# Expert weights loaded between the attention's last stores, and a new order at the end of the cross stage

## The chip, the cores and the metric

One core of one Trainium2 chip runs the kernel. The metric is the device time of one launch in microseconds.

## The reference, cut to what matters

A decoder layer on 64 x 64 tokens of width 256: strided local attention, cross attention to 64 context rows, and a mixture of experts with a shared part.

```python
x = x + _L0_attn_ref(_layernorm(x), wq, wk, wv, wo, g)                 # 8 keys per token, stride 8, 16 heads
x = x + _L0_xattn_ref(_layernorm(x), W_qkv, W_o, ..., ctx, ctx, 54)    # the 54 best of 64 context rows
x = x + _L0_ffn_ref(_layernorm(x), gate_w, gate_b, w1_shared, ..., w3_routed)

def _L0_ffn_ref(x, ...):
    scores = sigmoid(einsum('ed,btd->bte', gate_w, x)) + gate_b        # 16 experts
    weights, indices = top_k(scores, 4)
    weights = weights / weights.sum(-1, keepdims=True)
    shared_out = silu(x @ w1_shared) * (x @ w3_shared) @ w2_shared     # 176 hidden columns
    h3 = silu((x @ w1_routed[e]) * (x @ w3_routed[e]))                 # for every chosen expert e
    routed_out = sum over e of weights[e] * (h3 @ w2_routed[e])
    return shared_out + routed_out
```

## The kernel before

The front phase runs attention on 16 pairs of 128-token tiles and then the cross stage on 8 groups of 512 tokens; a hand-written order interleaves the last pairs with the first groups. The attention's result goes to DRAM (`x_scratch`) and is read back group by group. For each group the cross stage computes the cross attention, the gate and the shared expert, chooses four experts a token, and GpSimd scatters the normalised rows by 16 indirect DMAs, two in flight at most, to a slot list per expert in DRAM (`xs_scratch`). When all have landed, a barrier ends the phase, and the expert phase works through 143 tiles of 128 slots: load, transpose, three products per layer with fp32 split into two fp32r halves, and a scatter-add to the output. The expert weights (8 transfers of w13, 4 of w2) are issued by SyncE in the first six turns of its loop over groups; ScalarE and the vector engine split w13 into halves (`w13_hi`, and the rest in `w13`) at the end of the front phase, and w2 in the first 16 steps of the expert phase. `w13_hi` and `w2_hi` hold buffers of the cross stage until then.

Of the kernel before, what the change touches and what calls it, by code (L numbers as in the profile page):

```python
# [22 lines left out]
P = 128  # L23
# [9 lines left out]
GT = 4  # L33
# [19 lines left out]
PIECES = 12  # L53

# [8 lines left out]
class Flow:  # L63
# [11 lines left out]
    def wait(self, eng, n, j=None):  # L75

        v = (n + self.lead) * self.per + (self.per if j is None else j)
        if not (isinstance(v, int) and v <= self.lead * self.per):
# [3 lines left out]
AttentionPart = namedtuple("AttentionPart", "run store start ops first_rows_stored rows_stored keys_read products_read "  # L82
                           "queries_read sums_read turned_read added")


def attention_part(nc, t, cross, banks, sb, sem, flow):
# [7 lines left out]
    v_sb, ot, xh = sb("v_sb", [P, 2, KR, D]), sb("ot", [P, 2, 2, DC, P]), sb("xh", [P, 2, D])  # L94
# [4 lines left out]
    k_sb, prod = sb("k_sb", [P, 2, KR, D]), sb("prod", [P, 2, WIN, H, DH + 1])  # L99
# [345 lines left out]
    def rows_stored(eng):  # L445

        for j in range(WIN, PAIRS):
            eng.wait_ge(s_st[j], 16)

# [94 lines left out]
    def start_tensor(eng):  # L544
# [10 lines left out]
        first_rows_stored, rows_stored, keys_read, products_read, queries_read, sums_read, turned_read, added)  # L555


class TileTable:
# [66 lines left out]
    def on_tensor(self, nc, eng, tri, ones, bank, side):  # L625
        eng.wait_ge(self.s_v, self.TILES)
        nc.tensor.matmul(bank[0:NE, 0:1], tri[0:NE, 0:NE], self.total[:, 0:1], start=True, stop=True).then_inc(self.s_p, 1)
        eng.wait_ge(self.s_v, self.PAST)
        nc.tensor.matmul(bank[0:1, 0:N_TILES], self.weight[:, 1:2], self.past[:, :], start=True, stop=True)
        nc.tensor.matmul(bank[0:1, N_TILES:2 * N_TILES], ones[0:NE, :], self.past[:, :], start=True,  # L630
                         stop=True).then_inc(self.s_p, 1)
        eng.wait_ge(self.s_v, self.REACH)
        sums = side[0:1, 0:N_TILES]
        nc.tensor.matmul(sums, self.step[:, 0:1], self.inside[:, :], start=True, stop=False)
        for g in range(NG):
            last = nc.tensor.matmul(sums, self.step[:, g + 1:g + 2], self.reach[:, g, :], start=False, stop=g == NG - 1)
        last.then_inc(self.s_p, 1)
# [54 lines left out]
CrossPart = namedtuple("CrossPart", "run ops sync_turn finish load_x1 load_ct table_load")  # L692


def cross_part(nc, t, keep, R, sb, sem, flow, att):
# [13 lines left out]
    xh2 = late[:, 0:G].rearrange("p (t d) -> p t d", t=GT)  # L709
    x2 = late[:, G:(1 + NX2) * G].rearrange("p (g t d) -> p g t d", g=NX2, t=GT)  # L710
    xt3 = late[:, (1 + NX2) * G:(1 + NX2 + NX3) * G].rearrange("p (g c n) -> p g c n", g=NX3, c=DC)
    rows = sb("rows", [P, NROW, GT, ROW])
# [9 lines left out]
    rden = sb("rdenb", [P, GT])  # L722
    th = sb("th", [P, GTOK])
# [75 lines left out]
    def xh2_free(eng, n):  # L799
        f["tA"].wait(eng, n - 1)  # L800
        if n == 0:
            att.first_rows_stored(eng)

    def row_free(eng, n):
        if n >= NROW:
            rows_landed(eng, n - NROW)
# [175 lines left out]
    def x2_(eng, n):  # L982

        f["pm"].wait(eng, n)
        f["x2"].wait(eng, n - 1)
        f["rd"].sig(nc.vector.reciprocal(rden[:, :], den[:, :]))
        f["y"].wait(eng, n)
        f["rd"].wait(eng, n)
        f["xhC"].wait(eng, n - NX2)
        f_out[n % NX2].wait(eng, n // NX2 - 1)  # L990
        for k in range(GT):
            last = nc.vector.scalar_tensor_tensor(x2[:, n % NX2, k, :], R[4 + k // 2][:, (k % 2) * D:(k % 2 + 1) * D],
                                                  rden[:, k:k + 1], x1[:, n % NX1, k, :], ALU.mult, ALU.add)
        f["x2"].sig(last)
# [10 lines left out]
    def t_c_ev(eng, n):  # L1005

        f["tC"].wait(eng, n)
        f["sh"].wait(eng, n - NX3)
        for ch in range(DC):
            f["tC_ev"].sig(nc.scalar.activation(xt3[:, n % NX3, ch, :], R[6 + ch][:, :], ACT.Copy))  # L1010
# [5 lines left out]
    def rest_mm(eng, n):  # L1016

        f["tC_ev"].wait(eng, n)
        for ch in range(DC):
            last = nc.tensor.matmul(R[6][:, :], wrest[:, ch, :], xt3[:, n % NX3, ch, :], start=ch == 0, stop=ch == DC - 1)  # L1020
        f["lg"].sig(last)
# [115 lines left out]
    def sh_mm(eng, n):  # L1137

        f["tC_ev"].wait(eng, n)
        f["xf"].wait(eng, 2 * (n - 1) + 1)  # L1140
        if n == 0:
            att.turned_read(eng)
            att.added(eng)
        for bank, w in ((2, w1s), (3, w3s)):
            for ch in range(DC):
                last = nc.tensor.matmul(R[bank][:, :], w[:, ch, :], xt3[:, n % NX3, ch, :], start=ch == 0, stop=ch == DC - 1)
        f["sh"].sig(last)
# [66 lines left out]
    def load_weights(eng, k):  # L1214

        s_w = keep["s_w"]
        if k < 2 * DC * 2:
            ch, e = k % DC, slice(k // DC * NE // 4, (k // DC + 1) * NE // 4)
            eng.dma_start(keep["w13"][:, ch, e, :], t["w13r"][ch, :, e, :]).then_inc(s_w, 16)
        else:  # L1220
            c, half = (k - 4 * DC) % 2, (k - 4 * DC) // 2
            e = slice(half * NE // 2, (half + 1) * NE // 2)
            eng.dma_start(keep["w2_lo"][:, c, e, :].bitcast(F32), t["w2r"][c, :, e, :]).then_inc(s_w, 16)
# [7 lines left out]
    def table_mm(eng, n):  # L1231

        if n == NG - 1:
            tile_table.on_tensor(nc, eng, tri, tile_one, R[7], R[6])
# [21 lines left out]

    at_0, at_1, xf_0, xf_1, ys_0, ys_1 = at_mm(0), at_mm(1), xf_(0), xf_(1), ys_mm(0), ys_mm(1)

    def table_load(eng):
# [4 lines left out]
        t=[(1, sc_mm), (2, t_c), (3, sh_mm), (1, p_t), (0, t_a), (1, y_mm), (2, rest_mm), (0, at_1), (2, l_t),  # L1264
           (0, at_0), (0, bp_mm), (2, rk_mm), (3, ys_0), (3, ys_1), (2, table_mm)],
        v=[(1, negs), (1, tops), (1, masks), (-1, stA), (3, split_lo(range(0, 4))), (1, x2_), (1, stC),
           (-1, root, NG + 2), (2, choose), (3, hs_), (3, split_lo(range(4, 7))), (2, shares), (2, spread), (2, hsr_),
           (3, xf_0), (3, xf_1), (2, table), (3, split_lo(range(7, NE)))],
        s=[(1, expo), (2, t_c_ev), (1, p_t_ev), (0, t_a_ev), (3, g1_), (2, th_), (0, at_ev), (2, g1r_), (1, xhC),
           (-1, xhA), (0, bp_ev), (2, split_hi(range(0, 7))), (3, split_hi(range(7, NE)))],  # L1270
# [9 lines left out]
    def zeros(eng, n):  # L1280

        att.first_rows_stored(eng)
        nc.vector.memset(rows[:, :, :, ID:ROW], 0.0).then_inc(s_zero, 1)
        nc.vector.memset(prt[:, :, :], 0.0).then_inc(s_zero, 1)
        nc.vector.memset(hsr[:, :, :], 0.0).then_inc(s_zero, 1)
        eng.wait_ge(s_zero, 3)

    def sync_turn(eng, i):

        if NX1 < i + 2 < NG:  # L1290
            load_x1(eng, i + 2)
        if i == NG + 2:
            store_pads(eng)
        if 0 <= i - 3:
            store_out(0)(eng, i - 3)
        if 3 < i + 2 < NG:
            load_ct(eng, i + 2)
        if i < PIECES // 2:
            load_weights(eng, 2 * i)
        if 0 <= i - 3:  # L1300
            store_out(1)(eng, i - 3)
        if i < PIECES // 2:
            load_weights(eng, 2 * i + 1)
# [13 lines left out]
    return CrossPart(run, ops, sync_turn, finish, load_x1, load_ct, table_load)  # L1317


def front_phase(nc, t, keep, outer):  # L1320

    ctx = ExitStack()
    with ctx:
# [22 lines left out]
        with ExitStack() as early:  # L1346
# [24 lines left out]
            stA:1 add:12 root:1 x2_:0 add:13 stC:0 stA:2 add:14 root:2 negs:1 tops:1 masks:1 add:15 stA:3 choose:0  # L1371
            shares:0 spread:0 x2_:1 stC:1 negs:2 root:3 tops:2 masks:2 hsr_:0 x2_:2 hs_:0 stC:2 stA:4 choose:1 root:4
# [15 lines left out]
        @block.sync  # L1388
        def _(eng):
            open_flows(eng, flows)  # L1390
            att.start["y"](eng)
            pre.load(eng, t)
            for j in range(WIN + 1):
                att.store(eng, j)
            att.first_rows_stored(eng)
            for n in range(NX1):
                pre.load_x1(eng, t, n)
            for j in range(WIN + 1, PAIRS):
                att.store(eng, j)
                if j == PAIRS - 3:  # L1400
                    cross.load_ct(eng, 2)
                if j == PAIRS - 2:
                    cross.load_x1(eng, NX1)
                    cross.load_ct(eng, 3)
            att.rows_stored(eng)
            cross.table_load(eng)
            for i in range(NG + LAST):
                cross.sync_turn(eng, i)
            cross.finish(eng)
# [26 lines left out]
def expert_phase(nc, t, keep):  # L1436

    ctx = ExitStack()
    with ctx:  # L1439
# [25 lines left out]
        s_hi, s_lo = sem("sc_hi"), sem("sc_lo")  # L1465
# [5 lines left out]
        def split_hi(eng, n, p):  # L1471

            if n < NE:
                nc.scalar.activation(w2_hi[:, :, n, :], w2_lo[:, :, n, :].bitcast(F32), ACT.Copy).then_inc(s_hi, 1)  # L1474

        def split_lo(eng, n, p):

            if n < NE:
                eng.wait_ge(s_hi, n + 1)
                nc.vector.tensor_tensor(w2_lo[:, :, n, :], w2_lo[:, :, n, :].bitcast(F32), w2_hi[:, :, n, :].bitcast(F32),  # L1480
# [193 lines left out]
def decoder_layer(nc, t):  # L1674

    with ExitStack() as ctx:
# [9 lines left out]
        for name in ("x1", "out"):  # L1686
# [5 lines left out]
                    **{n: sem(n + "_exp") for n in ("s_w", "s_pad_at", "s_hi", "s_lo")})  # L1692
# [51 lines left out]
```

## Time and profile before

| what | value |
|---|---|
| time, median of 3 runs | 757.45 us (754.23 to 760.1) |
| the profiled execution's own time | 759.45 us |
| its span | 757.6 us |
| granted TensorE clock, mean | 0.928 |
| front phase, by the first load of the expert phase | up to 448.3 us |

```profile
span 757.6 us, 15757 instructions
...
PE 628.3 (83%) x4034; PEld 541.6 (71%) x4034; DVE 578.3 (76%) x1750; ACT 414.8 (55%) x1134; POOL 456.0 (60%) x360
...
PE   1888869978689999989575119999999999999994
...
DVE  5899957999876887747637528888888888888883
ACT  4886535531246655454341217767666666666662
POOL 3557493536204444466766633777777776878875
PEclk9999898999799999999787659999999999999998
DMA  9920000300166565633336334788888887888885
GB/s 291 306 66 29 24 19 29 112 29 16 55 237 208 176 204 207 232 130 130 109 131 231 137 103 91 124 138 141 142 143 142 143 140 116 147 148 147 144 125 57
...
L1627 POOL DMA_INDIRECT out_dram<-yw,xg x143 | 222.0, 1552 | 87.8 <-issue 59.7
L1133 POOL DMA_INDIRECT xs_scratch<-rows,slot x128 | 126.0, 985 | 123.4 <-DMA xs_scratch<-rows,slot 81.4
```

Each digit of the page's second part stands for 18.9 us. The cross stage begins beside the last pairs of the attention in slice 8 (from 0); the attention ends in slice 11, the cross stage in slice 23, and behind it comes the expert phase. L1133 is the scatter of the cross stage, L1627 the scatter-add of the expert phase.

### The profile page before, as it was taken

How to read it: one execution, taken by the hardware profiler on the slowest of the kernel's cores; microseconds unless marked ns; L12 is line 12 of the kernel's file. 1: busy time of each engine (PE TensorE's matmuls, PEld its weight loads, DVE VectorE, ACT ScalarE, POOL GpSimd, SP SyncE). 2: the span in 40 equal slices, each digit the busy share in tenths (PEclk: the TensorE clock that was granted, in tenths of full speed). 3: DMA queues.
4: the chain of work that ended last, by engine and by line, in shares of the span. 5: the costliest groups of instructions: out<-in, count | busy, mean ns of one | idle time of the engine just before them, and what ended most of it. 6: DMA issues, size and time to landing. Idle time of an engine off the chain costs nothing. (4 is left out here: it accounts for less than half of the span.)

```text
span 757.6 us, 15757 instructions
## 1 busy us (share of the span) xinstructions
PE 628.3 (83%) x4034; PEld 541.6 (71%) x4034; DVE 578.3 (76%) x1750; ACT 414.8 (55%) x1134; POOL 456.0 (60%) x360
## 2 busy tenths in 40 slices
PE   1888869978689999989575119999999999999994
PEld 1776758857555676566352118999999999999993
DVE  5899957999876887747637528888888888888883
ACT  4886535531246655454341217767666666666662
POOL 3557493536204444466766633777777776878875
PEclk9999898999799999999787659999999999999998
DMA  9920000300166565633336334788888887888885
GB/s 291 306 66 29 24 19 29 112 29 16 55 237 208 176 204 207 232 130 130 109 131 231 137 103 91 124 138 141 142 143 142 143 140 116 147 148 147 144 125 57
DMA packets 76950, 100.32 MB, mean 132 GB/s; under 512 B 9728, under 2 KB 70160, under 8 KB 76304
## 3 DMA queue, kind: packets, MB, share of 16 engines
q0 software_dynamic: 26736, 37.64, 27.5%
q1 hardware_dynamic: 47952, 59.58, 26.3%
q10 hardware_dynamic: 2176, 2.10, 0.9%
q8 instruction: 37, 0.61, 0.4%
q14 instruction: 49, 0.40, 0.2%
HBM read 50.91 MB, written 52.95 MB: 137 GB/s over the span
## 5 line engine op out<-in xcount | busy, mean ns | idle before, releaser
L1627 POOL DMA_INDIRECT out_dram<-yw,xg x143 | 222.0, 1552 | 87.8 <-issue 59.7
L1133 POOL DMA_INDIRECT xs_scratch<-rows,slot x128 | 126.0, 985 | 123.4 <-DMA xs_scratch<-rows,slot 81.4
L336 POOL TENSOR_TENSOR pv<-v_sb,pr 128x256 f32<-128x256 f32 (+7 forms) x32 | 68.5, 2153 | 66.0 <-DVE pr L325 47.6
L1510 PE MATMUL cbank<-w_hi,xtc_hi 128*128 x286 | 105.6, 369 | 1.6 <-DVE xtc_lo L1522 0.9
L1510 PE MATMUL cbank<-w_hi,xtc_lo 128*128 x286 | 93.4, 327 | 0.0
L1510 PE MATMUL cbank<-w,xtc_hi 128*128 x286 | 92.6, 324 | 0.0
L1510 PE MATMUL cbank<-w_hi,stc_hi 112*128 (+1 forms) x286 | 81.2, 284 | 1.0 <-DVE stc_hi L1592 1.0
L1499 PE MATMUL cbank<-identb,xg 128*128 128x128 f32 x286 | 55.6, 276 | 31.5 <-DMA xg<-xs_scratch 31.5
L1510 PE MATMUL cbank<-w_lo,stc_hi 112*128 (+1 forms) x286 | 81.0, 283 | 0.0
L1564 DVE TENSOR_TENSOR hh<-cbank,h 128x176 f32<-128x176 f32 x143 | 48.8, 341 | 41.7 <-ACT h L1558 41.4
L1570 ACT ACTIVATE sgc<-hh 128x128 f32<-128x128 f32 x143 | 44.4, 311 | 60.5 <-DVE hh L1564 60.1
L1613 DVE TENSOR_SCALAR yw<-cbank,xg 128x256 f32<-128x256 f32 x143 | 69.2, 484 | 5.3 <-PE cbank L1510 0.6
L1558 ACT ACTIVATE h<-cbank 128x176 f32<-128x176 f32 x143 | 45.5, 318 | 31.1 <-PE cbank L1510 30.8
L1522 DVE TENSOR_TENSOR xtc_lo<-cbank,xtc_hi 128x256 fp32r<-128x256 f32 x143 | 59.3, 415 | 1.4 <-ACT xtc_hi L1517 1.4
L1499 PEld LDWEIGHTS cbank<-identb,xg 128*128 128x128 f32 x286 | 35.5, 142 | 32.4 <-DMA xg<-xs_scratch 32.3
L1510 PEld LDWEIGHTS cbank<-w_hi,xtc_hi 128*128 128x128 f32 x286 | 54.6, 191 | 4.6 <-issue 4.6
L1510 PEld LDWEIGHTS cbank<-w_hi,stc_hi 112*128 112x128 f32 (+1 forms) x286 | 53.9, 188 | 2.0 <-issue 1.7
L1510 PEld LDWEIGHTS cbank<-w,xtc_hi 128*128 128x128 f32 x286 | 54.9, 192 | 0.0
L1510 PEld LDWEIGHTS cbank<-w_lo,stc_hi 112*128 112x128 f32 (+1 forms) x286 | 54.4, 190 | 0.0
L1510 PEld LDWEIGHTS cbank<-w_hi,xtc_lo 128*128 128x128 f32 x286 | 54.3, 190 | 0.0
L1585 ACT ACTIVATE stc_hi<-cbank 128x256 fp32r<-128x256 f32 x143 | 53.6, 375 | 0.9 <-PE cbank L1579 0.9
L1517 ACT ACTIVATE xtc_hi<-cbank 128x256 fp32r<-128x256 f32 x143 | 52.2, 365 | 1.9 <-PE cbank L1499 1.9
(230 smaller groups left out, 1632.5 us busy)
## 6 DMA issues: line engine op xcount, KB each, us to landing
xg<-xs_scratch SPq DMA_DIRECT2D x143, 144.0 KB, 2.7
w<-w13r_dram SPq DMA_DIRECT2D x8, 704.0 KB, 6.7
w_hi<-ctx_t_dram SPq DMA_DIRECT2D x8, 512.0 KB, 4.6
w_hi<-x_scratch SPq DMA_DIRECT2D x8, 512.0 KB, 4.3
out_dram<-w_hi SPq DMA_DIRECT2D x16, 256.0 KB, 2.7
w_lo<-w2r_dram SPq DMA_DIRECT2D x4, 1024.0 KB, 9.2
xs_scratch<-pads_dram SPq DMA_DIRECT2D x1, 2304.0 KB, 11.2
xs_scratch<-pad_row SPq DMA_DIRECT2D x16, 144.0 KB, 1.8
```

The costliest lines, as they stand in the source:

```text
L336: f_pv.sig(nc.gpsimd.tensor_tensor(pv[:, m % PVR, 0:w, :].rearrange("p l (h d) -> p l h d", h=H), v_sb[:, a, at:at + w, :].rearrange("p l ...
L1133: nc.gpsimd.indirect_dma_start(t["xs"], bass.IndirectOffsetOnAxis(ap=slot[:, n % 2, k:k + 1].bitcast(U32), axis=0), rows[:, n % NROW, k // ...
L1499: last = nc.tensor.transpose(R[p % 2][:, ch * P:(ch + 1) * P], xg[:, p, ch * P:(ch + 1) * P], ident[:, :])
L1510: last = nc.tensor.matmul(out, stationary, moving, start=j == 0, stop=j == len(pairs) - 1)
L1517: f["t_hi"].sig(nc.scalar.activation(xt_hi[:, p % 2, :, :], x_t(p), ACT.Copy))
L1522: f["t_ev"].sig(nc.vector.tensor_tensor(xt_lo[:, p % 2, :, :], x_t(p), xt_hi[:, p % 2, :, :].bitcast(F32), ALU.subtract))
L1558: f["h2"].sig(nc.scalar.activation(h2[:, p % 2, :], R[2 + p % 2][:, HID:2 * HID], ACT.Copy))
L1564: f["hh"].sig(nc.vector.tensor_tensor(hh[:, p % 2, :], R[2 + p % 2][:, 0:HID], h2[:, p % 2, :], ALU.mult))
L1570: nc.scalar.activation(sg[:, p % 2, 0:P], hh[:, p % 2, 0:P], ACT.Silu)
L1585: f["st_hi"].sig(nc.scalar.activation(st_hi[:, p % 2, :, :], s_tr(p), ACT.Copy))
L1613: f["y_ev"].sig(nc.vector.tensor_scalar(yw[:, p % YB, :], R[6 + p % 2][:, 0:D], xg[:, p, bass.ds(c, 1)], None, ALU.mult))
L1627: nc.gpsimd.indirect_dma_start(t["out"], bass.IndirectOffsetOnAxis(ap=xg[:, p, ID:ID + 1].bitcast(U32), axis=0), yw[:, p % YB, :], None, c ...
```

## The change

- The expert weights are issued between the stores of pairs 11 to 15 of the attention, each behind the last reader of the attention's tile in whose memory it lands; none is left in the loop over groups. The context and input loads of the third and fourth group stay in that stretch.
- To allow this, some tiles change places in SBUF (`k_sb` and `prod` go ahead of `pv`, `rows` behind `rdenb`, `x2` and `xh2` are exchanged in `w2_hi`), and the waits on the attention are taken anew.
- On the vector engine the clearing of `rows` and `hsr` moves behind the last `add`, and the statistics of the fourth group behind the first routing.
- ScalarE splits the first seven experts of w13 one turn earlier and the other nine one turn earlier too; the vector engine takes the first seven in one piece ahead of the last `choose`.
- The first eight experts of w2 are split at the end of the front phase (`split2_hi`, `split2_lo`); the expert phase splits the other eight in its first eight steps.
- The last product of the tile table (`before_mm`) moves behind the shared expert's products of the last group.

```diff
--- before.py
+++ after.py
...
 FLY = 2
 PIECES = 12
+NE_EARLY = 8
 
...
@@ -91,12 +92,12 @@
     wv_t = sb("wv_t", [P, DC, D], R32)
     xt_hi, xt_lo = (sb(n, [P, 2, 2, DC, P], R32) for n in ("xt_hi", "xt_lo"))
     x_of.append(sb("x_second", [P, WIN, 2, D]))
-    v_sb, ot, xh = sb("v_sb", [P, 2, KR, D]), sb("ot", [P, 2, 2, DC, P]), sb("xh", [P, 2, D])
+    v_sb, xh, ot = sb("v_sb", [P, 2, KR, D]), sb("xh", [P, 2, D]), sb("ot", [P, 2, 2, DC, P])
+    k_sb, prod = sb("k_sb", [P, 2, KR, D]), sb("prod", [P, 2, WIN, H, DH + 1])
     pv, wo_t = sb("pv", [P, PVR, WIN, D]), sb("wo_t", [P, DC, D])
     xt_f, pr, sc = sb("xt_f", [P, 2, DC, P]), sb("pr", [P, 2, 2, WIN, H]), sb("sc", [P, 2, WIN, H])
     qk_scale, vo_scale = sb("qk_scale", [P, 1]), sb("vo_scale", [P, 1])
     mv, ve, rs = sb("mv", [P, 2 * PAIRS, 2]), sb("a_ve", [P, 2, 2 * PAIRS]), sb("a_rs", [P, 2, 2 * PAIRS])
-    k_sb, prod = sb("k_sb", [P, 2, KR, D]), sb("prod", [P, 2, WIN, H, DH + 1])
     nm, rs1, rq = (sb(n, [P, 2 * PAIRS]) for n in ("nm", "rs1", "rq"))
     g_col, power = sb("g_col", [P, DC]), sb("power", [P, 2, 2 * QUAD])
     stats, mx = sb("stats", [P, 2, 2, 6]), sb("mx", [P, 2, H])
@@ -442,10 +443,18 @@
         for k in range(WIN):
             eng.wait_ge(s_st[k], 16)
 
-    def rows_stored(eng):
-
-        for j in range(WIN, PAIRS):
+    def rows_stored(eng, first=WIN, last=PAIRS - 1):
+
+        for j in range(first, last + 1):
             eng.wait_ge(s_st[j], 16)
+
+    def values_read(eng):
+
+        f_pv.wait(eng, PAIRS - 1)
+
+    def weighed_read(eng):
+
+        f_o.wait(eng, PAIRS - 1)
 
     def keys_read(eng):
...
@@ -622,13 +631,15 @@
         eng.wait_ge(self.s_p, 3)
         link(v.tensor_scalar(before[:, :], side[0:1, 0:N_TILES], 0.0, 1.0, ALU.max, ALU.add))
 
-    def on_tensor(self, nc, eng, tri, ones, bank, side):
+    def tiles_on_tensor(self, nc, eng, tri, ones, bank):
         eng.wait_ge(self.s_v, self.TILES)
         nc.tensor.matmul(bank[0:NE, 0:1], tri[0:NE, 0:NE], self.total[:, 0:1], start=True, stop=True).then_inc(self.s_p, 1)
         eng.wait_ge(self.s_v, self.PAST)
         nc.tensor.matmul(bank[0:1, 0:N_TILES], self.weight[:, 1:2], self.past[:, :], start=True, stop=True)
         nc.tensor.matmul(bank[0:1, N_TILES:2 * N_TILES], ones[0:NE, :], self.past[:, :], start=True,
                          stop=True).then_inc(self.s_p, 1)
+
+    def before_on_tensor(self, nc, eng, side):
         eng.wait_ge(self.s_v, self.REACH)
         sums = side[0:1, 0:N_TILES]
...
@@ -706,10 +717,9 @@
     x1 = pre.x1
     bp, at_ = pre.bp, pre.at
     xt2 = place[:, 7 * G:9 * G].rearrange("p (g c n) -> p g c n", g=2, c=DC)
-    xh2 = late[:, 0:G].rearrange("p (t d) -> p t d", t=GT)
-    x2 = late[:, G:(1 + NX2) * G].rearrange("p (g t d) -> p g t d", g=NX2, t=GT)
+    x2 = late[:, 0:NX2 * G].rearrange("p (g t d) -> p g t d", g=NX2, t=GT)
+    xh2 = late[:, NX2 * G:(1 + NX2) * G].rearrange("p (t d) -> p t d", t=GT)
     xt3 = late[:, (1 + NX2) * G:(1 + NX2 + NX3) * G].rearrange("p (g c n) -> p g c n", g=NX3, c=DC)
-    rows = sb("rows", [P, NROW, GT, ROW])
     mx = sb("mxb", [P, GT])
     neg = sb("neg", [P, GT, NCTX])
     neg2 = sb("neg2", [P, GT, NCTX])
...
@@ -799,9 +810,11 @@
     def xh2_free(eng, n):
         f["tA"].wait(eng, n - 1)
         if n == 0:
-            att.first_rows_stored(eng)
+            att.products_read(eng)
 
     def row_free(eng, n):
+        if n == 0:
+            att.weighed_read(eng)
         if n >= NROW:
             rows_landed(eng, n - NROW)
 
@@ -988,6 +1001,8 @@
         f["rd"].wait(eng, n)
         f["xhC"].wait(eng, n - NX2)
         f_out[n % NX2].wait(eng, n // NX2 - 1)
+        if n == 0:
+            att.first_rows_stored(eng)
         for k in range(GT):
             last = nc.vector.scalar_tensor_tensor(x2[:, n % NX2, k, :], R[4 + k // 2][:, (k % 2) * D:(k % 2 + 1) * D],
                                                   rden[:, k:k + 1], x1[:, n % NX1, k, :], ALU.mult, ALU.add)
@@ -1007,7 +1022,7 @@
         f["tC"].wait(eng, n)
         f["sh"].wait(eng, n - NX3)
         for ch in range(DC):
-            f["tC_ev"].sig(nc.scalar.activation(xt3[:, n % NX3, ch, :], R[6 + ch][:, :], ACT.Copy))
+            f["tC_ev"].sig(nc.scalar.activation(xt3[:, (n + 1) % NX3, ch, :], R[6 + ch][:, :], ACT.Copy))
 
     LG, RK, TOT = 0, GT * NE, 2 * GT * NE
     RESTS = slice(0, REST)
@@ -1017,7 +1032,7 @@
 
         f["tC_ev"].wait(eng, n)
         for ch in range(DC):
-            last = nc.tensor.matmul(R[6][:, :], wrest[:, ch, :], xt3[:, n % NX3, ch, :], start=ch == 0, stop=ch == DC - 1)
+            last = nc.tensor.matmul(R[6][:, :], wrest[:, ch, :], xt3[:, (n + 1) % NX3, ch, :], start=ch == 0, stop=ch == DC - 1)
         f["lg"].sig(last)
 
     def th_(eng, n):
@@ -1143,7 +1158,7 @@
             att.added(eng)
         for bank, w in ((2, w1s), (3, w3s)):
             for ch in range(DC):
-                last = nc.tensor.matmul(R[bank][:, :], w[:, ch, :], xt3[:, n % NX3, ch, :], start=ch == 0, stop=ch == DC - 1)
+                last = nc.tensor.matmul(R[bank][:, :], w[:, ch, :], xt3[:, (n + 1) % NX3, ch, :], start=ch == 0, stop=ch == DC - 1)
         f["sh"].sig(last)
 
...
@@ -1211,16 +1226,15 @@
             at = eng.value_load(keep["pad_at"][0:1, e:e + 1], min_val=e * SLOTS, max_val=(e + 1) * SLOTS - P)
             eng.dma_start(t["xs"][bass.ds(at, P), :], pre.pad_row[:, :]).then_inc(s_pads, 16)
 
-    def load_weights(eng, k):
-
-        s_w = keep["s_w"]
-        if k < 2 * DC * 2:
-            ch, e = k % DC, slice(k // DC * NE // 4, (k // DC + 1) * NE // 4)
-            eng.dma_start(keep["w13"][:, ch, e, :], t["w13r"][ch, :, e, :]).then_inc(s_w, 16)
-        else:
-            c, half = (k - 4 * DC) % 2, (k - 4 * DC) // 2
-            e = slice(half * NE // 2, (half + 1) * NE // 2)
-            eng.dma_start(keep["w2_lo"][:, c, e, :].bitcast(F32), t["w2r"][c, :, e, :]).then_inc(s_w, 16)
+    def load_w13(eng, ch, quarter):
+
+        e = slice(quarter * NE // 4, (quarter + 1) * NE // 4)
+        eng.dma_start(keep["w13"][:, ch, e, :], t["w13r"][ch, :, e, :]).then_inc(keep["s_w"], 16)
+
+    def load_w2(eng, c, half):
+
+        e = slice(half * NE // 2, (half + 1) * NE // 2)
+        eng.dma_start(keep["w2_lo"][:, c, e, :].bitcast(F32), t["w2r"][c, :, e, :]).then_inc(keep["s_w"], 16)
...
@@ -1231,7 +1245,12 @@
     def table_mm(eng, n):
 
         if n == NG - 1:
-            tile_table.on_tensor(nc, eng, tri, tile_one, R[7], R[6])
+            tile_table.tiles_on_tensor(nc, eng, tri, tile_one, R[7])
+
+    def before_mm(eng, n):
+
+        if n == NG - 1:
+            tile_table.before_on_tensor(nc, eng, R[6])
 
     def split_hi(experts):
 
@@ -1254,6 +1273,24 @@
                                             keep["w13_hi"][:, :, e, :].bitcast(F32), ALU.subtract).then_inc(keep["s_lo"], 1)
         return go
 
+    def split2_hi(eng, n):
+
+        if n == NG - 1:
+            for k in range(2):
+                f_out[k].wait(eng, 1)
+            f["tA"].wait(eng, NG - 1)
+            f["sh"].wait(eng, NG - NX3)
+            for e in range(NE_EARLY):
+                nc.scalar.activation(keep["w2_hi"][:, :, e, :], keep["w2_lo"][:, :, e, :].bitcast(F32), ACT.Copy).then_inc(keep["s_hi2"], 1)
+
+    def split2_lo(eng, n):
+
+        if n == NG - 1:
+            for e in range(NE_EARLY):
+                eng.wait_ge(keep["s_hi2"], e + 1)
+                nc.vector.tensor_tensor(keep["w2_lo"][:, :, e, :], keep["w2_lo"][:, :, e, :].bitcast(F32),
+                                        keep["w2_hi"][:, :, e, :].bitcast(F32), ALU.subtract).then_inc(keep["s_lo2"], 1)
+
     at_0, at_1, xf_0, xf_1, ys_0, ys_1 = at_mm(0), at_mm(1), xf_(0), xf_(1), ys_mm(0), ys_mm(1)
 
     def table_load(eng):
@@ -1261,13 +1298,13 @@
         tile_table.load(eng, t)
 
     order = dict(
-        t=[(1, sc_mm), (2, t_c), (3, sh_mm), (1, p_t), (0, t_a), (1, y_mm), (2, rest_mm), (0, at_1), (2, l_t),
+        t=[(1, sc_mm), (2, t_c), (3, sh_mm), (3, before_mm), (1, p_t), (0, t_a), (1, y_mm), (2, rest_mm), (0, at_1), (2, l_t),
            (0, at_0), (0, bp_mm), (2, rk_mm), (3, ys_0), (3, ys_1), (2, table_mm)],
-        v=[(1, negs), (1, tops), (1, masks), (-1, stA), (3, split_lo(range(0, 4))), (1, x2_), (1, stC),
-           (-1, root, NG + 2), (2, choose), (3, hs_), (3, split_lo(range(4, 7))), (2, shares), (2, spread), (2, hsr_),
-           (3, xf_0), (3, xf_1), (2, table), (3, split_lo(range(7, NE)))],
+        v=[(1, negs), (1, tops), (1, masks), (-1, stA), (1, x2_), (1, stC),
+           (-1, root, NG + 2), (2, split_lo(range(0, 7))), (2, choose), (3, hs_), (2, shares), (2, spread), (2, hsr_),
+           (3, xf_0), (3, xf_1), (2, table), (3, split_lo(range(7, NE))), (3, split2_lo)],
         s=[(1, expo), (2, t_c_ev), (1, p_t_ev), (0, t_a_ev), (3, g1_), (2, th_), (0, at_ev), (2, g1r_), (1, xhC),
-           (-1, xhA), (0, bp_ev), (2, split_hi(range(0, 7))), (3, split_hi(range(7, NE)))],
+           (-1, xhA), (0, bp_ev), (1, split_hi(range(0, 7))), (2, split_hi(range(7, NE))), (3, split2_hi)],
         g=[(3, scatter(2)), (3, scatter(3)), (2, scatter(0)), (2, scatter(1))])
 
     def run(eng, who, done):
...
@@ -1279,11 +1316,13 @@
 
     def zeros(eng, n):
 
-        att.first_rows_stored(eng)
-        nc.vector.memset(rows[:, :, :, ID:ROW], 0.0).then_inc(s_zero, 1)
-        nc.vector.memset(prt[:, :, :], 0.0).then_inc(s_zero, 1)
-        nc.vector.memset(hsr[:, :, :], 0.0).then_inc(s_zero, 1)
-        eng.wait_ge(s_zero, 3)
+        if n == 0:
+            nc.vector.memset(prt[:, :, :], 0.0).then_inc(s_zero, 1)
+        else:
+            att.added(eng)
+            nc.vector.memset(rows[:, :, :, ID:ROW], 0.0).then_inc(s_zero, 1)
+            nc.vector.memset(hsr[:, :, :], 0.0).then_inc(s_zero, 1)
+        eng.wait_ge(s_zero, 1 + 2 * n)
 
     def sync_turn(eng, i):
 
@@ -1295,12 +1334,8 @@
             store_out(0)(eng, i - 3)
         if 3 < i + 2 < NG:
             load_ct(eng, i + 2)
-        if i < PIECES // 2:
-            load_weights(eng, 2 * i)
         if 0 <= i - 3:
             store_out(1)(eng, i - 3)
-        if i < PIECES // 2:
-            load_weights(eng, 2 * i + 1)
 
     def finish(eng):
 
@@ -1314,7 +1349,7 @@
                xhC=xhC, t_c=t_c, t_c_ev=t_c_ev, rest_mm=rest_mm, th_=th_, l_t=l_t, g1r_=g1r_, hsr_=hsr_, choose=choose,
                shares=shares, spread=spread, rk_mm=rk_mm, sh_mm=sh_mm, zeros=zeros,
                hs_=hs_, g1_=g1_, xf_0=xf_0, xf_1=xf_1, ys_0=ys_0, ys_1=ys_1)
-    return CrossPart(run, ops, sync_turn, finish, load_x1, load_ct, table_load)
+    return CrossPart(run, ops, sync_turn, finish, load_x1, load_ct, load_w13, load_w2, table_load)
 
 
 def front_phase(nc, t, keep, outer):
@@ -1368,8 +1403,8 @@
         """
         passage["v"] = """
             stA:0 add:9 root:0 scores:14 add:10 weigh:13 scores:15 weigh:14 zeros:0 negs:0 add:11 tops:0 weigh:15 masks:0
-            stA:1 add:12 root:1 x2_:0 add:13 stC:0 stA:2 add:14 root:2 negs:1 tops:1 masks:1 add:15 stA:3 choose:0
-            shares:0 spread:0 x2_:1 stC:1 negs:2 root:3 tops:2 masks:2 hsr_:0 x2_:2 hs_:0 stC:2 stA:4 choose:1 root:4
+            stA:1 add:12 root:1 x2_:0 add:13 stC:0 stA:2 add:14 root:2 negs:1 tops:1 masks:1 add:15 zeros:1 choose:0
+            shares:0 spread:0 stA:3 x2_:1 stC:1 negs:2 root:3 tops:2 masks:2 hsr_:0 x2_:2 hs_:0 stC:2 stA:4 choose:1 root:4
             shares:1 spread:1 hsr_:1 xf_0:0 xf_1:0 negs:3 tops:3 masks:3 stA:5 hs_:1 choose:2 shares:2 x2_:3 stC:3 hsr_:2
             root:5 spread:2 xf_0:1 xf_1:1 negs:4 tops:4 masks:4 stA:6 x2_:4 stC:4 root:6
         """
@@ -1395,14 +1430,32 @@
             att.first_rows_stored(eng)
             for n in range(NX1):
                 pre.load_x1(eng, t, n)
-            for j in range(WIN + 1, PAIRS):
+            for j in range(WIN + 1, WIN + 3):
                 att.store(eng, j)
-                if j == PAIRS - 3:
-                    cross.load_ct(eng, 2)
-                if j == PAIRS - 2:
-                    cross.load_x1(eng, NX1)
-                    cross.load_ct(eng, 3)
-            att.rows_stored(eng)
+            cross.load_ct(eng, 2)
+            att.keys_read(eng)
+            for half in range(2):
+                for c in range(2):
+                    cross.load_w2(eng, c, half)
+            att.store(eng, WIN + 3)
+            att.rows_stored(eng, WIN, WIN + 2)
+            cross.load_w13(eng, 0, 0)
+            cross.load_ct(eng, 3)
+            att.store(eng, WIN + 4)
+            att.values_read(eng)
+            for piece in range(3):
+                cross.load_w13(eng, 1, piece)
+            att.store(eng, WIN + 5)
+            cross.load_x1(eng, NX1)
+            cross.load_w13(eng, 0, 3)
+            att.store(eng, WIN + 6)
+            att.rows_stored(eng, WIN + 3, WIN + 5)
+            cross.load_w13(eng, 0, 1)
+            att.store(eng, WIN + 7)
+            att.rows_stored(eng, WIN + 6)
+            att.added(eng)
+            cross.load_w13(eng, 0, 2)
+            cross.load_w13(eng, 1, 3)
             cross.table_load(eng)
             for i in range(NG + LAST):
...
@@ -1462,7 +1515,7 @@
         s_e = [sem(f"sc_e{k}") for k in range(U)]
         f_o = [Flow(sem(f"sc_o{k}"), 16, 0) for k in range(U)]
         f = {n: Flow(sem("fc_" + n)) for n in ("t", "t_hi", "t_ev", "h", "h2", "hh", "sg", "st", "st_hi", "st_ev", "y", "y_ev")}
-        s_hi, s_lo = sem("sc_hi"), sem("sc_lo")
+        s_hi, s_lo = keep["s_hi2"], keep["s_lo2"]
 
         def settle(eng):
 
@@ -1470,14 +1523,16 @@
 
         def split_hi(eng, n, p):
 
-            if n < NE:
-                nc.scalar.activation(w2_hi[:, :, n, :], w2_lo[:, :, n, :].bitcast(F32), ACT.Copy).then_inc(s_hi, 1)
+            e = NE_EARLY + n
+            if e < NE:
+                nc.scalar.activation(w2_hi[:, :, e, :], w2_lo[:, :, e, :].bitcast(F32), ACT.Copy).then_inc(s_hi, 1)
 
         def split_lo(eng, n, p):
 
-            if n < NE:
-                eng.wait_ge(s_hi, n + 1)
-                nc.vector.tensor_tensor(w2_lo[:, :, n, :], w2_lo[:, :, n, :].bitcast(F32), w2_hi[:, :, n, :].bitcast(F32),
+            e = NE_EARLY + n
+            if e < NE:
+                eng.wait_ge(s_hi, e + 1)
+                nc.vector.tensor_tensor(w2_lo[:, :, e, :], w2_lo[:, :, e, :].bitcast(F32), w2_hi[:, :, e, :].bitcast(F32),
                                         ALU.subtract).then_inc(s_lo, 1)
 
```

## Rows read from the trace of the kernel before

**Rows 1.** Timeline of SyncE's queue: start, length, line, transfer.

```profile
279.47 0.46 SPq L1223 DMA_DIRECT2D w_lo<-w2r_dram  x1
...
302.98 0.55 SPq L1223 DMA_DIRECT2D w_lo<-w2r_dram  x1
```

**Rows 2.** Timeline: start, length, engine, line, operation, idle time before and its releaser.

```profile
287.81 0.96 POOL L1133 DMA_INDIRECT xs_scratch<-rows,slot  x1 [6.13 <-DMA xs_scratch<-rows,slot]
...
311.28 0.96 POOL L1133 DMA_INDIRECT xs_scratch<-rows,slot  x1 [6.28 <-DMA xs_scratch<-rows,slot]
...
442.59 0.96 POOL L1133 DMA_INDIRECT xs_scratch<-rows,slot  x1 [0.47 <-DMA xs_scratch<-rows,slot]
447.14 2.19 ACT L1474 ACTIVATE w_hi<-w_lo 128x512 fp32r<-128x512 f32 x4 [26.24 <-PEq L1323]
```

**Rows 3.** Waits from 256 to 398 us: total, times, longest.

```profile
ACT rows L787 <- DMA xs_scratch<-rows,slot: 19.0, 4, 8.8
...
DVE slot L1108 <- DMA xs_scratch<-rows,slot: 6.6, 2, 4.0
```

More of the change, by code:

```diff
@@ L79, in wait @@
             eng.wait_ge(self.sem, v)
-AttentionPart = namedtuple("AttentionPart", "run store start ops first_rows_stored rows_stored keys_read products_read "
-                           "queries_read sums_read turned_read added")
+AttentionPart = namedtuple("AttentionPart", "run store start ops first_rows_stored rows_stored values_read weighed_read keys_read "
+                           "products_read queries_read sums_read turned_read added")
 def attention_part(nc, t, cross, banks, sb, sem, flow):
@@ L554, in attention_part @@
              weigh=weigh, values=values),
-        first_rows_stored, rows_stored, keys_read, products_read, queries_read, sums_read, turned_read, added)
+        first_rows_stored, rows_stored, values_read, weighed_read, keys_read, products_read, queries_read, sums_read, turned_read, added)
 class TileTable:
@@ L689, in load @@
         eng.dma_start(t["out"][TOK + P:N_OUT, :], t["pads"][P:P + N_PAD, 0:D]).then_inc(self.s_pad, 16)
-CrossPart = namedtuple("CrossPart", "run ops sync_turn finish load_x1 load_ct table_load")
+CrossPart = namedtuple("CrossPart", "run ops sync_turn finish load_x1 load_ct load_w13 load_w2 table_load")
 def cross_part(nc, t, keep, R, sb, sem, flow, att):
@@ L722, in cross_part @@
     rden = sb("rdenb", [P, GT])
+    rows = sb("rows", [P, NROW, GT, ROW])
     th = sb("th", [P, GTOK])
@@ L1691, in decoder_layer @@
                     before=sb("before", [1, N_TILES], I32), pad_at=sb("pad_at", [1, NE], I32),
-                    **{n: sem(n + "_exp") for n in ("s_w", "s_pad_at", "s_hi", "s_lo")})
+                    **{n: sem(n + "_exp") for n in ("s_w", "s_pad_at", "s_hi", "s_lo", "s_hi2", "s_lo2")})
         t["x1h"] = t["x1"].rearrange("(g p a) d -> g p a d", p=P, a=WIN)
```

## The prediction

> The cross stage ends with the GpSimd scatters. The slots of the last group are ready at 396.8 us, but 32 scatters are then left and the last starts at 442.59 us; ScalarE's work on the experts resumes at 447.14 us [rows 2]. Upstream work is held back by them: the vector engine waited 6.6 us for scatters before it wrote slots, ScalarE 19.0 us before it wrote rows [rows 3]. So the end of this chain sets the start of the expert phase.
>
> Undisturbed scatters follow each other every 1.3 to 1.45 us, about 0.4 us of it wait, but they stop while big loads are in flight. Behind the expert-weight loads issued from 279.5 us come waits of up to 6.13 us, and behind those of 303 us one of 6.28 us [rows 1, 2]; behind those of 234.7 us the trace has 4.70 us, and behind those of 259 us 3.51, 1.35 and 2.36 us. The change moves all these loads to before or about the first scatter (226.95 us), between attention stores. The four clusters cost about 4.3 + 6 + 8 + 6.5 = 25 us. The first gives nothing, since the second group's slots are not ready before about 256 us, and part of the second belongs to the context load and the output stores, which stay. I count 17 us.
>
> The first splits of w13 move to where ScalarE idles for 6.18 us and the vector engine for 7.32 us, ahead of the last routing, and so do not delay it. Eight second-layer splits (0.6 us on ScalarE, 0.7 us on the vector engine each) move from the start of the expert phase, where four of them take 2.19 us of ScalarE before its first tile [rows 2], into time in which both engines wait for the scatters. I count 1.5 us of that. Vector work before the barrier ends near 427 us now; 5.5 us of splits more, with the last group earlier, keep it below the new end of the scatters, about 426 us.
>
> The sum is 757.5 - 17 - 1.5 = 739 us.
>
> The strongest way to slower: the loads, up to 4 MB at once ahead of attention stores, delay these stores and the inputs read back from them, the first groups start 25 us later, and the time is 765 us.
>
> I predict 739 us, range 728 to 750; faster by over 1% 0.87, within 1% 0.09, slower 0.04.

## The result and the profile after

The changed kernel takes 747.51 us (744.77 to 750.58), the kernel before, with one run more, 757.59 us (754.23 to 760.1): a ratio of 0.9866, 95% interval 0.9825 to 0.9908, so about 10 us or 1.3% faster. The profiled execution has a span of 748.8 us. From its page, the lines that bear on the scatters (L1148 is now the scatter of the cross stage):

```profile
span 748.8 us, 15757 instructions
...
PE 624.7 (83%) x4034; PEld 540.2 (72%) x4034; DVE 578.9 (77%) x1750; ACT 415.2 (55%) x1134; POOL 457.5 (61%) x360
...
POOL 3457594535304454566766724777777776878875
...
DMA  9920000316663344433236434888888886878974
...
L1148 POOL DMA_INDIRECT xs_scratch<-rows,slot x128 | 127.5, 996 | 116.5 <-DMA xs_scratch<-rows,slot 69.8
```

The idle time of GpSimd ahead of the scatters went from 123.4 to 116.5 us, what ended it at a landing from 81.4 to 69.8 us. Three stretches tell where the time went. Profiles of kernels with the same attention differ by 3 to 4.5 us in the attention alone (the first scatter starts at 223.5 to 228.0 us in the fourteen profiles of this document), so the front phase is measured from the first scatter here and below, up to the first tile load of the expert phase.

| stretch | before | after |
|---|---|---|
| up to the first scatter | 226.95 us | 226.77 us |
| first scatter to first tile load (448.34 and 442.36 us) | 221.4 us | 215.6 us |
| first tile load to the end of the span | 309.3 us | 306.4 us |

The timeline of SyncE's queue after; L1237 is w2, L1232 w13, L1219 the context, L1205 the output store:

```profile
174.79 2.27 SPq L1237 DMA_DIRECT2D w_lo<-w2r_dram  x4
...
197.03 1.42 SPq L1232 DMA_DIRECT2D w<-w13r_dram  x3
...
217.76 0.82 SPq L1232 DMA_DIRECT2D w<-w13r_dram  x2
...
279.69 0.38 SPq L1205 DMA_DIRECT2D out_dram<-w_hi  x1
280.16 0.45 SPq L1219 DMA_DIRECT2D w_hi<-ctx_t_dram  x1
280.66 0.44 SPq L1205 DMA_DIRECT2D out_dram<-w_hi  x1
```

The w2 loads are issued at 174.8 us and the last of w13 at 217.8 us, all ahead of the first scatter at 226.77 us, and that scatter starts no later than before. In the kernel before, four of the twelve (w13) were issued at 218.6 us, ahead of the scatters too; the other eight, four of w13 and four of w2, fell among them. At 280 us, where [rows 1] had w2 loads, only two output stores of 256 KB and one context load of 512 KB are left.

The timeline of GpSimd after, to be held against [rows 2]; the brackets give the idle time before the scatter and what ended it:

```profile
258.61 0.96 POOL L1148 DMA_INDIRECT xs_scratch<-rows,slot  x1 [3.70 <-DVE slot L1123]
...
263.94 0.96 POOL L1148 DMA_INDIRECT xs_scratch<-rows,slot  x1 [3.11 <-DMA xs_scratch<-rows,slot]
...
287.89 0.96 POOL L1148 DMA_INDIRECT xs_scratch<-rows,slot  x1 [5.18 <-DMA xs_scratch<-rows,slot]
...
310.69 0.96 POOL L1148 DMA_INDIRECT xs_scratch<-rows,slot  x1 [4.74 <-DMA xs_scratch<-rows,slot]
...
436.60 0.96 POOL L1148 DMA_INDIRECT xs_scratch<-rows,slot  x1 [0.34 <-DMA xs_scratch<-rows,slot]
```

The waits of 6.13 and 6.28 us are still there, as 5.18 and 4.74 us. The second to the fourth bracket answer to waits that the prediction took for the weights' doing. The first row is a new wait, for the second group's slots (L1123). ScalarE's first work on the experts follows at 441.16 us (447.14 before):

```profile
441.16 2.19 ACT L1528 ACTIVATE w_hi<-w_lo 128x512 fp32r<-128x512 f32 x4 [31.51 <-PEq L1358]
```

And of the waits from 256 to 398 us, the largest:

```profile
POOL xs_scratch L1148 <- DMA xs_scratch<-rows,slot: 50.3, 69, 5.2
```

The two rows of [rows 3] have shrunk: the vector engine waited 0.3 us for scatters before it wrote slots (6.6 before), and ScalarE's wait of 19.0 us for scatters ahead of `rows` is gone (it now waits 7.2 us there, for the vector engine).

### The profile page after: what moved, and what is told of

The parts are those of the page before. It is cut to its first block and busy times, and to the rows that moved or that the text cites. A ratio compares the mean times of both kernels' runs of the same rounds, so it can differ in the third digit from the quotient of the medians.

```text
span 748.8 us, 15757 instructions
## 1 busy us (share of the span) xinstructions
PE 624.7 (83%) x4034; PEld 540.2 (72%) x4034; DVE 578.9 (77%) x1750; ACT 415.2 (55%) x1134; POOL 457.5 (61%) x360
## 5 line engine op out<-in xcount | busy, mean ns | idle before, releaser
L1148 POOL DMA_INDIRECT xs_scratch<-rows,slot x128 | 127.5, 996 | 116.5 <-DMA xs_scratch<-rows,slot 69.8
```

Of the source, the lines that this page charges most:

```text
L1148: nc.gpsimd.indirect_dma_start(t["xs"], bass.IndirectOffsetOnAxis(ap=slot[:, n % 2, k:k + 1].bitcast(U32), axis=0), rows[:, n % NROW, k // ...
```

## The experiments

All kernels here have one thing more than the two of the study: GpSimd raises the count that a scatter-add waits for to at least 1 before it waits.

```diff
-            eng.wait_ge(s_done, others_before[n % BULK])
+            if not held:
+                held.append(eng.alloc_register("held"))
+            eng.reg_alu(held[0], others_before[n % BULK], 1, ALU.max)
+            eng.wait_ge(s_done, held[0])
```

**The changed kernel with this alone.**

> The changed kernel with one thing more: GpSimd raises the count that each scatter-add of the expert phase waits for to at least 1 in a register of its own. The value is never below 1, so nothing but one register operation per tile is added, on an engine that is not the bound. Every kernel of the study has it, so this one is what they are compared with. Expected within 2 us of 747.5 us.

It took 750.03 us (748.31 to 752.58), 0.9907 of the kernel before (0.9872 to 0.9942), 0.5 us outside what was expected; its profiled execution has a span of 746.5 us, 216.5 us from the first scatter to the first tile load and 306.3 us from there on. It is the kernel that the others are compared with. Against the kernel before, 756.45 us beside it, it gains 6.4 us and not 10; the two gains agree within their intervals.

**The weight loads put back among the scatters.**

```diff
+        if i < PIECES // 2:
+            load_weights(eng, 2 * i)
         if 0 <= i - 3:
             store_out(1)(eng, i - 3)
+        if i < PIECES // 2:
+            load_weights(eng, 2 * i + 1)
...
-            for half in range(2):
-                for c in range(2):
-                    cross.load_w2(eng, c, half)
```

> The changed kernel with the 12 expert-weight loads put back into the first six turns of SyncE's loop over groups; tile places, order of the work and early splits stay. Theory A: the loads among the scatters cost the front phase what the two traces differ by between the scatters of the second and the fourth group (68.0 us against 60.2 us), so the time rises by 5 to 8 us, and waits of about 6 us before scatters come back near 288 and 311 us. Rival B: the new order gave the gain and the loads nothing; the time rises by less than 2 us.

The rest of the edit, not shown, puts the stores of the last pairs and the context and input loads of the third and fourth group back into their old order; these are all issued ahead of the first scatter in either kernel.

755.9 us, 5.9 us more than the kernel without it, and 221.3 us from the first scatter on, as in the kernel before (221.4). The waits came back:

```profile
285.19 0.96 POOL L1148 DMA_INDIRECT xs_scratch<-rows,slot  x1 [5.56 <-DMA xs_scratch<-rows,slot]
...
309.38 0.96 POOL L1148 DMA_INDIRECT xs_scratch<-rows,slot  x1 [6.04 <-DMA xs_scratch<-rows,slot]
```

So theory A holds for the placement of the loads, and rival B falls: the new order of the work, which this kernel has, does not shorten the front phase by itself. The median is only 0.6 us below that of the kernel before (756.45), although the expert phase is 3.0 us shorter in the profile; the medians do not resolve that part.

**The other transfers of the bursts cut: both, then each alone.**

```diff
-        eng.dma_start(ct[:, n % 2, :, :], t["ctx_t"][n, :, :, :])
+        cols = slice(0, 16 if n > 3 else GTOK)
+        eng.dma_start(ct[:, n % 2, :, cols], t["ctx_t"][n, :, :, cols])
...
-            eng.dma_start(t["out"][h * 2 * P:(h + 1) * 2 * P, :] ..., x2_half(n, part))
+            cols = slice(0, 16 if n < 3 else D)
+            eng.dma_start(t["out"][h * 2 * P:(h + 1) * 2 * P, cols] ..., x2_half(n, part)[:, :, cols])
```

> The changed kernel with the other transfers among the scatters cut to a sixteenth or less: the context loads of groups 4 to 7 bring 16 of 512 columns, the output stores of groups 0 to 2 write 16 of 256 columns, so the later groups work with old context and part of the output is missing; all other work is the same. Theory A: the waits of 3.1, 5.2 and 4.7 us that the changed kernel still has at 264, 288 and 311 us come from these 1 MB bursts (issued at 259, 280 and 303 us); they fall to under 1.5 us and the time falls by 6 to 10 us. Rival C: the waits come from elsewhere (GpSimd's own descriptor writing) or the groups arrive too late for it to matter; the time falls by less than 2 us and the waits stay.

> The changed kernel with the context loads of groups 4 to 7 cut to 16 of 512 columns each, so that the later groups work with old context; the output stores stay whole. Cutting both kinds of transfer brought 216.5 us from the first scatter to the expert phase down to 206.7 us. If the context loads are the cause of the waits near 264, 288 and 308 us, most of that, 5 to 9 us, is gained here; if the output stores are, under 3 us.

> The changed kernel with the output stores of groups 0 to 2 cut to 16 of 256 columns, so that part of the output is missing; the context loads stay whole. The other half of the pair: under 3 us gained if the context loads are the cause of the waits, 5 to 9 us if the output stores are. Gains that don't add up to the 9.8 us of both would mean that it is their falling together that counts.

| kernel | time, ratio to before | first scatter to first tile load |
|---|---|---|
| changed kernel | 750.0 us, 0.9907 (0.9872 to 0.9942) | 216.5 us |
| both cut | 740.5 us, 0.9762 (0.9725 to 0.9799) | 206.7 us |
| context loads cut | 743.6 us, 0.9781 (0.9738 to 0.9823) | 209.5 us |
| output stores cut | 747.1 us, 0.9850 (0.9794 to 0.9906) | 213.7 us |

GpSimd's timeline near 284 and 308 us with both cut, with the context loads cut and, third, with the output stores cut:

```profile
283.95 0.95 POOL L1148 DMA_INDIRECT xs_scratch<-rows,slot  x1 [2.12 <-DMA xs_scratch<-rows,slot]
...
308.21 0.96 POOL L1148 DMA_INDIRECT xs_scratch<-rows,slot  x1 [2.35 <-DMA xs_scratch<-rows,slot]
```

```profile
282.94 0.96 POOL L1148 DMA_INDIRECT xs_scratch<-rows,slot  x1 [0.94 <-DMA xs_scratch<-rows,slot]
...
308.92 0.95 POOL L1148 DMA_INDIRECT xs_scratch<-rows,slot  x1 [2.35 <-DMA xs_scratch<-rows,slot]
```

```profile
284.53 0.96 POOL L1148 DMA_INDIRECT xs_scratch<-rows,slot  x1 [4.02 <-DMA xs_scratch<-rows,slot]
...
307.73 0.96 POOL L1148 DMA_INDIRECT xs_scratch<-rows,slot  x1 [4.04 <-DMA xs_scratch<-rows,slot]
```

A single wait is a poor measure: the two that are 5.18 and 4.74 us in the changed kernel are 3.14 and 3.85 us in the kernel that these are compared with. Without the context loads they are 0.94 and 2.35 us, and without the output stores 4.02 and 4.04 us. By the whole stretch the transfers cost 9.8 us together, 7.0 us of it the context loads and 2.8 us the output stores, and these two add up. The last two rows were measured where the kernel before took 760.4 us, the first two where it took 756.5 us, so their times cannot be subtracted from one another; the ratios give 11 us for both, 9.5 and 4 us for each alone, give or take 4 us, and do not settle whether they add up. Rival C falls. The waits do not all go below 1.5 us, as was expected: some of 2.1 to 2.6 us stay; the input loads, for one, are still in place.

**The weight loads among the scatters without those others.** Both edits above together.

> The changed kernel with the weight loads back in the loop over groups and, at the same time, the context loads of groups 4 to 7 and the output stores of groups 0 to 2 cut to 16 columns, so that the weights are nearly alone in their bursts; later groups work with old context and part of the output is missing. Two scatters in flight. Beside the kernel with the small transfers and without the weight loads (740.5 us; 206.7 us from the first scatter to the expert phase): theory G, a burst stops the chain once, whoever fills it, so that what shares a burst costs little more; then the weights cost clearly more alone than the 4.8 to 5.9 us that they cost beside the others, 8 to 12 us, and the front phase takes 215 to 219 us. Rival H, costs add up; then 5 to 6 us again, 212 to 213 us.

751.61 us, ratio 0.9925 (0.9896 to 0.9954), and 216.0 us from the first scatter on, 9.3 us more than without the weights:

```profile
288.55 0.96 POOL L1148 DMA_INDIRECT xs_scratch<-rows,slot  x1 [4.44 <-DMA xs_scratch<-rows,slot]
...
311.76 0.96 POOL L1148 DMA_INDIRECT xs_scratch<-rows,slot  x1 [4.32 <-DMA xs_scratch<-rows,slot]
```

The weights alone cost 9.3 us, the others alone 9.8 us, and all together 221.3 - 206.7 = 14.6 us, not 19.1. The ratios say the same: 12 and 11 us alone, 17 us together. Rival H falls, and of theory G this much is shown: the weights share a part of their cost with what is issued beside them. That a burst costs the same whoever fills it is not: the context loads and the output stores fall into the same bursts, and their costs add up (7.0 + 2.8 = 9.8 us).

**No early splits of the second layer.**

```diff
-NE_EARLY = 8
+NE_EARLY = 0
```

> The changed kernel with none of the second layer's splits in the front phase; all sixteen are made in the first steps of the expert phase, as before. The expert phase, from its first tile load to the end, took 309.3 us before and 306.4 us after. Theory D: this is the early splits' doing, and the time rises by 2 to 3 us with the front phase unchanged. Rival E: it is the spread of single executions; the time changes by less than 1 us.

The front phase stays (216.7 us), the expert phase goes from 306.3 to 309.6 us. The median rises by only 1.5 us (751.54), within the spread of the runs and less than the 2 to 3 us expected, so the 3.3 us rest on the profiles. They agree: each of the three profiled kernels that split all sixteen experts in the expert phase (the one before among them) has 309.3 to 309.6 us, each of the ten with eight early 306.2 to 306.5 us. TensorE by stretches of 10 us, the third and the fourth from the first tile load, first of the kernel before, then after, then with no early splits; the columns are stretch, length, and busy time of PE, its weight loads, DVE, ACT and POOL, the granted clock, and the DMA's share and GB/s:

```profile
468.30:478.30 10.00, 9.67 (x67) 8.65 (x66) 9.51 (x26) 7.64 (x27) 6.42 (x5) 1.00 0.71 115
478.30:488.30 10.00, 9.80 (x70) 9.31 (x69) 8.86 (x28) 7.02 (x26) 7.03 (x5) 1.00 0.70 118
```

```profile
462.40:472.40 10.00, 10.00 (x78) 10.00 (x77) 8.24 (x26) 6.86 (x26) 8.14 (x7) 1.00 0.81 137
472.40:482.40 10.00, 10.00 (x78) 10.00 (x77) 8.24 (x26) 6.86 (x26) 7.71 (x6) 1.00 0.80 138
```

```profile
462.50:472.50 10.00, 9.68 (x66) 8.70 (x66) 9.51 (x26) 7.64 (x27) 6.51 (x5) 1.00 0.71 117
472.50:482.50 10.00, 9.92 (x71) 9.29 (x70) 8.85 (x28) 7.02 (x26) 6.96 (x5) 1.00 0.70 115
```

With the early splits TensorE is busy without a gap from the third stretch on, without them from about the fifth.

**Three and four scatters in flight.**

```diff
-FLY = 2
+FLY = 3
```

> The changed kernel with three scatters in flight instead of two. If the landing of the scatter before last is what the chain pays for (one every 1.3 to 1.45 us, plus every burst), scatters follow each other at 1.26 us (0.96 us busy and 0.30 us of issue) and the front phase shrinks by 8 to 15 us. If instead the 16 DMA engines serve scatters no faster, or the groups' slots come too late, less than 3 us.

> The changed kernel with four scatters in flight. As with three; by the first theory 2 to 4 us more than with three, because a burst of 5 us is then bridged by more scatters issued ahead of it; by the second no difference between three and four.

733.64 us with three (ratio 0.9661, 0.9620 to 0.9701) and 733.59 us with four; the front phase takes 199.8 and 198.7 us. The waits near 283 and 307 us were 2.73 and 3.12 us with three. The gain of three is larger than the 8 to 15 us expected, that of four is none where 2 to 4 us were: with four GpSimd waits only 5.2 us for landings any more (17.4 with three), but 24.2 us for slots (14.8), so the groups come too late for it. What ends last with three:

```profile
414.77 1.29 POOL L1148 DMA_INDIRECT xs_scratch<-rows,slot  x1 [0.31 <-issue]
415.95 4.90 DVE L1291 TENSOR_TENSOR w_lo<-w_lo,w_hi 128x512 fp32r<-128x512 f32 x8
422.33 2.19 ACT L1528 ACTIVATE w_hi<-w_lo 128x512 fp32r<-128x512 f32 x4 [15.03 <-PEq L1358]
```

The last scatter starts at 414.77 us, but the early w2 splits (L1291) run on the vector engine up to 420.85 us, and ScalarE goes on at 422.33 us. The scatters no longer end the front phase.

**The kernel before, and the loads put back, with three in flight; and four early splits.**

> The kernel before, with three scatters in flight instead of two. Theory A says that the change worked on the front phase only through the scatter chain. If a third scatter in flight bridges the bursts, the weight loads among the scatters hardly cost anything any more: the front phase from the first scatter on takes 200 to 206 us (221.4 with two; 199.8 for the changed kernel with three), and the kernel is 4 to 8 us above the changed kernel with three (733.6 us), 3 of them in the expert phase. Rival F: the loads slow the scatters by their bytes however many are in flight; the front phase then stays 5 to 6 us longer than the changed kernel's and the kernel 9 us or more above it.

> The changed kernel with the weight loads back in the loop over groups and three scatters in flight. With two in flight putting the loads back cost 5.9 us. Theory A with bridging: under 3 us here. Rival F: 5 to 6 us again.

> The changed kernel with three scatters in flight and four instead of eight experts of the second layer split early. With three in flight the last scatter starts at 414.8 us but the vector engine is busy with these splits up to 420.9 us, so it sets the barrier: four fewer take 2.5 us off the front phase and give 1.6 us back in the expert phase. Expected 0 to 2 us under the 733.6 us with eight; if the scatters' landing sets the barrier instead, 1 to 2 us above it.

| three in flight | time, ratio to before | first scatter to first tile load | expert phase |
|---|---|---|---|
| kernel before | 737.25 us, 0.9734 (0.9696 to 0.9773) | 199.5 us | 309.3 us |
| changed kernel, loads back | 734.17 us, 0.9700 (0.9666 to 0.9733) | 199.8 us | 306.4 us |
| changed kernel | 733.64 us, 0.9661 (0.9620 to 0.9701) | 199.8 us | 306.3 us |
| changed kernel, four early splits | 733.24 us, 0.9687 (0.9652 to 0.9721) | 197.2 us | 307.8 us |

The end of the front phase of the kernel before with three in flight, with the last splits of w13 on the vector engine (L1253), the last scatter and ScalarE's first work on the experts:

```profile
415.85 7.29 DVE L1253 TENSOR_TENSOR w<-w,w_hi 128x704 fp32r<-128x704 f32 x9
416.23 1.33 POOL L1133 DMA_INDIRECT xs_scratch<-rows,slot  x1 [0.30 <-issue]
424.63 2.19 ACT L1474 ACTIVATE w_hi<-w_lo 128x512 fp32r<-128x512 f32 x4 [7.81 <-PEq L1323]
```

Here too the vector engine ends last: its splits end at 423.14 us and ScalarE goes on 1.5 us later, as it does 1.5 us after the w2 splits in the changed kernel. So the front phases of this table, 197.2 to 199.8 us, measure the vector engine's splits and not the scatters. The chain itself, from its first to its last scatter, takes 191.0 us in the changed kernel and 193.4 us with the loads put back (209.8 to 210.7 and 215.5 us with two in flight), and 189.9 us in the kernel before. Rival F falls: the loads cost the chain 2.5 us or nothing any more, and the vector engine's splits hide it. The new order of the work counts now: the nine last splits of w13 end 192.3 us after the first scatter in the changed kernel and 196.8 us in the kernel before, and the 4.5 us between them make room for nearly all of the eight w2 splits (4.9 us), which shorten the expert phase by 3 us.

The changed kernel stands in this table as measured elsewhere (the kernel before took 760.4 us there, 756.2 us beside the three others), so only the ratios compare: those of the three changed kernels lie within their intervals of each other. The kernel before took 3.1 us more than the changed kernel with the loads back, measured beside it, and that is the difference of their expert phases (309.3 and 306.4 us). Halving the early splits moves 2.6 us of front phase against 1.5 us of expert phase, which the times cannot tell from no difference.

## Why the prediction was right in direction and range, and its size nearly twice too large

The cause of the 10 us. The front phase ends with a chain of 128 indirect scatters on GpSimd (transfers of 144 KB to rows given by a list), two in flight at most, and big transfers issued meanwhile hold up their landing. The change takes the expert-weight loads out of that chain: eight of the twelve were issued among the scatters, 6.9 MB. With the loads put back and nearly all else kept the kernel took 755.9 instead of 750.0 us, and the stretch from the first scatter to the expert phase 221.3 instead of 216.5 us, the value of the kernel before (221.4). The other part is in the expert phase, 309.3 us before and 306.4 us after: with no second-layer split made early it took 309.6 us again. The two profiles differ by 5.8 us in the front phase and 2.9 us in the expert phase. The medians bear out the first part but resolve the second poorly: without the early splits the time rose by 1.5 us, and with only the loads put back it was 0.6 us below the kernel before; with three scatters in flight these two kernels, whose front phases are then equal within 0.3 us, were 3.1 us apart (734.2 and 737.3 us). Nor do they fix the 10 us: the changed kernel with one register operation more gained 6.4 us.

The forecast of 739 us was 8 us too low. That the 747.5 us lie inside its range of 728 to 750 us is in part luck: the largest term was three times too large (17 against 5.8 us), the repeat with one register operation more, 750.0 us, lies on the edge of the range, and the second term was too small by 1.4 us.

Point by point:

- *The scatter chain sets the end of the front phase.* Right in both kernels: ScalarE goes on 4.6 us after the last scatter starts (442.59 to 447.14 us before, 436.60 to 441.16 us after), while the vector engine is done by 427.2 and 423.2 us. Of the 32 scatters said to be left when the last slots are ready, the trace has 30. With three scatters in flight instead of two the stretch from the first scatter to the expert phase shortened from 216.5 to 199.8 us, and the kernel from 750.0 to 733.6 us.
- *The weight loads stop the scatters.* Right in kind: alone among the scatters, with context loads and output stores cut to a few columns, they cost 9.3 us.
- *Four clusters of waits cost 25 us, 17 of which go.* This is the step that failed: the term measured 4.8 to 5.9 us. The prediction put to the weights nearly everything of the waits that followed their issue, and set off only a part of the second cluster for the context load and the output stores, though these were issued within 2 us of them, from 257.8, 278.5 and 302.0 us on. These stop the chain without the weights too: the waits of 6.13 and 6.28 us became 5.18 and 4.74 us. Cutting them in the changed kernel brought a further 9.8 us. The gain also lies in fewer clusters than counted: the second group's sixteen scatters, with the clusters of 259 and 280 us, went from 39.1 to 32.0 us (37.3 and 32.5 us with the loads put back and without), but all that follows, with the cluster of 303 us, took 145.3 us before and 146.0 us after (146.1 and 146.0 us). A wait that several transfers cause belongs to none of them: 9.3 us for the weights and 9.8 us for the others, each alone, made 14.6 us together.
- *The first cluster gives nothing, since the second group's slots are late.* Right: in its place GpSimd waits 3.70 us for these slots at 258.61 us.
- *The early splits give 1.5 us.* Too low, 3 us by the profiles, and for another reason. The prediction took the gain from the four splits ahead of the first tile; but four splits of 2.19 us in all still stand there, those of later experts (441.16 us). The gain comes behind them, where the splits compete with the tiles' own work until 16 experts are split: in the third stretch of 10 us the vector engine was busy for 9.5 us with sixteen left and 8.2 us with eight, and TensorE did 67 and 78 matmuls. With eight left TensorE is without gaps 20 us after the first load, with sixteen it still was not after 30 us.
- *Vector work does not become the new end.* Right with two in flight. With three it no longer holds: the w2 splits then run 6 us past the start of the last scatter (420.85 against 414.77 us) and set the end, and in the kernel before the w13 splits do (423.14 against 416.23 us).
- *The way to slower: loads ahead of the attention's stores delay the first groups.* Did not happen; the first scatter starts at 226.77 us after and 226.95 us before.

With the terms as the profiles have them, about 6 us for the front phase and 3 us for the expert phase, the sum is 748.5 us.

What stays open: why a context load of 512 KB costs more (7.0 us for four of them) than its bytes would say beside weights of 6.9 MB (9.3 us alone, with four loads of w13 and four of w2 among the scatters), how the engines share their time between a burst and the scatters, and why the medians show less of the expert phase's 3 us than the profiles.

## What to carry to other kernels

When a chain of small transfers stalls behind a burst (big transfers issued within 2 us or so of each other), list everything issued in that burst before pricing the removal of one part: what stays can keep most of the stall (here waits of 6.13 and 6.28 us became 5.18 and 4.74 us). Ask first how many of the small transfers may be in flight, for here one more in flight was worth 16 us (750.0 to 733.6 us; 19 us by the ratios to the kernel before), the moving of the loads 6 us; with one more in flight the loads cost the chain at most 2.5 us, and the front phase nothing, for another engine's work then ended last. Once a chain is shortened, look what ends behind it: here the vector engine's splits, so that the order of that work began to count. The combination that won, three in flight with the changed kernel, took 733.6 us, 3.4% under the kernel before.

## What the runs showed of the hardware

Stall and bytes do not go together. The burst at 280 us of 1 MB (two output stores of 256 KB, a context load of 512 KB) held the scatters up for 3.14 to 5.18 us in three kernels that differ in nothing there (5.18, 3.14 and 3.14 us), the same burst with 2 MB of weights more for 5.56 and 6.13 us in two, and those weights with hardly anything else for 4.44 us. The interference itself agrees with the Trainium skill, "DMA: Bandwidth & Descriptors", section "Issuing engines are not separate DMA queues", by which transfers started by SyncE and by GpSimd run on the same 16 DMA engines and interleave; in the kernel before, from 278 to 290 us, the queue of SyncE's transfers took 76.2% of the 16 engines' time and that of GpSimd's 13.4%. That the sharing goes by packets in turn, as its section "Queues, rings and completion order" states, would fit a stall that hardly grows with the bytes queued behind; no run here shows it.

With three scatters in flight 102 of the 127 follow the one before after 1.26 us (0.96 us busy and 0.30 us of issue), with two 49. A fourth changes nothing: 733.6 us both, and the chain takes 189.9 instead of 191.0 us from the first to the last scatter.
